# VectorE makes the neighbour mask graph by graph and sums each row in the same operation

## The chip, the cores and the metric

The kernel runs on one core of one Trainium2 chip. The metric is the device time of one execution in microseconds (us), lower is better. The engines of the core are TensorE (PE in the profile, its weight loads PEld), VectorE (DVE), ScalarE (ACT), GpSimd (POOL) and the sync engine that issues the transfers (SP).

## The reference

128 graphs of 128 nodes with 64 features go through one layer of message passing, a residual and a layer norm:

```
mask = (adj > 0.0)
W1a, W1b = W1[:F], W1[F:]
diff = x[:, :, None, :] - x[:, None, :, :]
h = relu((x @ W1a)[:, :, None, :] + diff @ W1b + b1)
hm = einsum('bjkh,bjk->bjh', h, mask)
deg = sum(mask, axis=-1)
out = layernorm(x + hm @ W2 + deg[..., None] * b2)
```

The mask keeps about a quarter of the neighbours. `deg`, the number of neighbours of each node, is used for the last term and also for the planning of the work.

## The kernel before

The 128 graphs are taken in 32 batches of G = 4. Two batches stand at each end of the program text, and a loop of 14 passes runs two batches per pass in between. For each graph the kernel does not visit all 128 neighbours of a node but only the real ones: each node's neighbours are numbered, and a one-hot matrix `pick` lets TensorE fetch the k-th neighbour's row for all nodes at once. Four such slots make a chunk; a graph has nine chunks, c = 0 to 8, held in three PSUM buffers `D`. ScalarE first writes the node's own term into a buffer (`D<-minus_u`, L425, "set" below), TensorE adds the neighbours (L943), and then the relu and the sum over slots are shared out: chunks 0, 3, 4, 6 and 8 are summed by VectorE into `run` (L691), chunk 2 by VectorE into `relu` (L708), chunks 1, 5 and 7 by ScalarE (L432), and GpSimd adds those up (L339, L345: two instructions each, back to back, then L347 and others). Nodes with more neighbours than eight chunks hold get extra "lanes" in chunk 7.

Each engine has its own instruction stream in a fixed order, and semaphores join them. Batch n also prepares batch n+1. In its first graph (gi = 0) VectorE does, between its sums: after chunk 2 `size_of_x` (L592); after chunk 3 `make_mask`, which waits for the transfer of the adjacency and for the last reader of the old mask; after chunk 5 `count_lanes` (degrees, then `above`, a comparison of each degree with 24 limits, then `lanes_b`, the number of lanes); after chunk 6 `power_of_two` (L598 to L610). On TensorE, after chunk 5 of that graph, `transpose_mask` (L832) waits for the mask; then come chunk 6, `transpose_size` (L893), chunks 7 and 8, `count_neighbours` (L837, L838), and `transpose_sum` (L917, L919), which waits for the first step of `power_of_two`. Chunk 0 of the next graph follows. On ScalarE the set of the next graph's chunk 0 waits for VectorE's sum of chunk 6 (they share a buffer); then follow the relu of chunk 7, the set of chunk 1 and `empty` (L456). VectorE's sum of the next graph's chunk 0 waits for `empty` and for TensorE's chunk 0.

`adj_in` is loaded two batches ahead by SP, which waits on `mask_done`. GpSimd's `scale_degrees` (L332) reads `degree` and adds one to `degree_done`; there are two `degree` tiles.

Of the kernel before, what the change touches and what calls it, by code (L numbers as in the profile page):

```python
# [9 lines left out]
ALU = mybir.AluOpType  # L10
ACT = mybir.ActivationFunctionType
AX = mybir.AxisListType


def wait(engine, semaphore, count):

    if not isinstance(count, int) or count > 0:
        engine.wait_ge(semaphore, count)


def gnn_layer(nc, x, adj, W1, b1, W2, b2, out):
# [10 lines left out]
    B, N, F = x.shape  # L32
# [3 lines left out]
    G = 4  # L36
# [31 lines left out]
    with ExitStack() as ctx:  # L68
        def sb(name, shape, dt):
            return ctx.enter_context(nc.sbuf_tensor(name, shape, dt))  # L70
# [4 lines left out]
        def sem(name):  # L75
            return ctx.enter_context(nc.semaphore(name))
# [29 lines left out]
        adj_in = [sb(f"adj_in{p}", [P, G, N], F32) for p in range(2)]  # L106
        x_in = [sb(f"x_in{p}", [P, G, F + 1], F32) for p in range(2)]
        mask = sb("mask", [P, G, N], BF16)
        mask_t = sb("mask_t", [P, G * N], BF16)
        slot = [sb(f"slot{p}", [P, CS, G * N], BF16) for p in range(2)]  # L110
        degree = [sb(f"degree{p}", [P, G], BF16) for p in range(2)]
# [71 lines left out]
        mask_done = sem("mask_done")  # L183
        mask_t_done = sem("mask_t_done")
        counted = sem("counted")
# [14 lines left out]
        degree_done = sem("degree_done")  # L200
# [23 lines left out]
        def for_batches(engine, batch):  # L224

            passes = (NB - 4) // 2
            for n in range(2):
                batch(n, n)
            with nc.Fori(0, passes, engines=bass.OrderedEngineSet([engine.engine]), hint_back_edge=True,
                         head_slot={engine.engine: 0}) as i:  # L230
                for p in range(2):
                    batch(2 * i + (p + 2), p)
            for n in range(2 + 2 * passes, NB):
                batch(n, n % 2)

        def among(first, index, count):

            return not isinstance(index, int) or index + first < count

        def known_above(index, least):  # L240
            return not isinstance(index, int) or index > least
# [8 lines left out]
        def landed(n, p):  # L250
            return 8 * (n - p) + 16
# [7 lines left out]
        @block.sync  # L259
        def _(sp):  # L260
            def load_adj(n, p):
                wait(sp, mask_done, n - 1)
                sp.dma_start(adj_in[p][:], adj[bass.ds(G * n, G)].rearrange("b j k -> j b k")).then_inc(adj_in_s[p], 16)

            def load_x(n, p):
                wait(sp, x_t_ready, G * (n - 1))
                sp.dma_start(x_in[p][:, :, 0:F], x[bass.ds(G * n, G)].rearrange("b j f -> j b f")).then_inc(x_in_s[p], 16)

            def store(b, q):
                sp.wait_ge(norm_done, b + 1)  # L270
                sp.dma_start(out[b], y[:, q]).then_inc(out_s[q], 16)

            load_adj(0, 0)
            sp.dma_start(w1a[:], W1[0:F]).then_inc(s_w, 16)
            sp.dma_start(w1b[:], W1[F:2 * F]).then_inc(s_w, 16)
            sp.dma_start(w_uv[F:F + 1, 0:H], b1.rearrange("(a h) -> a h", a=1)).then_inc(s_w, 16)
            load_x(0, 0)
            load_x(1, 1)
            sp.dma_start(w2_top[:], W2[0:HH]).then_inc(s_w, 16)
            sp.dma_start(w2_low[0:HH], W2[HH:H]).then_inc(s_w, 16)  # L280
            sp.dma_start(w2_low[HH:HH + 1], b2.rearrange("(a o) -> a o", a=1)).then_inc(s_w, 16)
            load_adj(1, 1)

            def batch(n, p):
                for gi in range(G):
                    b, q = G * n + gi, gi % 2
                    if gi == 3 and among(2, n, NB):
                        load_x(n + 2, p)
                    if gi == 0 and among(2, n, NB):
                        load_adj(n + 2, p)  # L290
                    if known_above(b, 1):
                        store(b - 2, q)

            for_batches(sp, batch)
            store(B - 2, 0)
            store(B - 1, 1)
            for q in range(2):
                sp.wait_ge(out_s[q], 8 * B)
# [262 lines left out]
        def _(dve):  # L561
# [53 lines left out]
                nc.vector.tensor_copy(scale[p][:], pv[:, 5 * G:7 * G]).then_inc(scale_done, 1)  # L615

            def make_mask(n, p):
                dve.wait_ge(adj_in_s[p], landed(n, p))
                wait(dve, mask_l_ready, n)
                nc.vector.tensor_scalar(mask[:], adj_in[p][:], 0.0, None, ALU.is_gt).then_inc(mask_done, 1)  # L620

            def count_lanes(n, p):

                dve.wait_ge(mask_done, n + 1)
                wait(dve, degree_done, n - 1)
                with nc.allow_low_precision(reason="whole numbers up to N"):
                    nc.vector.tensor_reduce(degree[p][:], mask[:], AX.X, ALU.add).then_inc(counted, 1)
                dve.wait_ge(counted, 3 * n + 1)
                nc.vector.tensor_tensor(above[:], degree[p][:].unsqueeze(2).to_broadcast([P, G, OC]), limits[:],  # L629
                                        ALU.is_gt).then_inc(counted, 1)  # L630
                dve.wait_ge(counted, 3 * n + 2)
                wait(dve, place_ready, n)
                with nc.allow_low_precision(reason="whole numbers up to OC"):
                    nc.vector.tensor_reduce(lanes_b[:], above[:], AX.X, ALU.add).then_inc(counted, 1)
# [115 lines left out]
            def beyond(b, q, p, gi):  # L750
# [7 lines left out]
                with nc.vector.Else():  # L758
                    nc.vector.sem_inc(o_step, OC + 1)
                    nc.vector.sem_inc(o_pick, OC)  # L760
                    nc.vector.sem_inc(o_acc, OC)

            make_mask(0, 0)
            count_lanes(0, 0)
            size_of_x(0, 0)
            power_of_two(0)
# [8 lines left out]
            def batch(n, p):  # L775
                later = among(1, n, NB)
                for gi in range(G):
                    b, q = G * n + gi, gi % 2
                    for c in range(C):
# [12 lines left out]
                        if later and (gi, c) == (0, 3):  # L792
                            make_mask(n + 1, 1 - p)
                        if later and (gi, c) == (0, 2):
                            size_of_x(n + 1, 1 - p)
                        if later and (gi, c) == (0, 5):
                            count_lanes(n + 1, 1 - p)
# [27 lines left out]
        def _(pe):  # L825
            def transpose_mask(n):
                wait(pe, z_done, G * (n - 1) - 1)
                if isinstance(n, int) and n == 1:
                    pe.wait_ge(w_ut_done, 1)
                pe.wait_ge(mask_done, n + 1)  # L830
                for g in range(G):
                    last = pe.matmul(pv[:, g * N:(g + 1) * N], mask[:, g], ident_b[:], start=True, stop=True)  # L832
                last.then_inc(mask_t_ready, 1)
# [5 lines left out]

            def sum_lanes(n, p):  # L840

                pe.wait_ge(counted, 3 * (n + 1))
                pe.wait_ge(slot_done, n + 1)
                wait(pe, z_done, G * (n - 1))
                if isinstance(n, int) and n == 1:
                    pe.wait_ge(centre_done, 1)
                pe.matmul(pv[:, 0:G], below_b[:], lanes_b[:], start=True, stop=True)
                pe.matmul(pv[:, G:2 * G], ident_b[:], lanes_b[:], start=True, stop=True)
                pe.matmul(pv[:, 2 * G:3 * G], ones_b[:], lanes_b[:], start=True, stop=True)
                pe.matmul(pv[:, 3 * G:4 * G], quarter_b[:], degree[p][:], start=True, stop=False)  # L850
                pe.matmul(pv[:, 3 * G:4 * G], ones_b[0:1], chunks_b[:], start=False, stop=True)
                pe.matmul(pv[:, 4 * G:5 * G], below_b[:], lanes_b[:], start=True, stop=False)
                pe.matmul(pv[:, 4 * G:5 * G], minus_b[:], lanes_b[:], start=False, stop=True)
                pe.wait_ge(top_done, 6 * (n + 1))
                pe.matmul(pv[:, 5 * G:7 * G], ones[0:G], scales[:], start=True, stop=True).then_inc(place_ready, 1)
# [163 lines left out]
            pe.matmul(pa[:, 0:2], ones[0:1], w_max[:], start=True, stop=True).then_inc(w_max_s, 1)  # L1019
            pe.wait_ge(w_max_s, 6)  # L1020
            transpose_mask(0)
            count_neighbours(0)
            transpose_size(0, -1)
            sum_lanes(0, 0)
            transpose_x(0, 0, 0, 0)
            project(0, 0)
# [3 lines left out]
            def batch(n, p):  # L1030
                later = among(1, n, NB)
                for gi in range(G):
# [4 lines left out]
                    for c in range(C):  # L1037
# [26 lines left out]
                        if later and (gi, c) == (0, 5):  # L1064
                            transpose_mask(n + 1)
# [4 lines left out]
                        if later and (gi, c) == (1, 4):  # L1070
                            sum_lanes(n + 1, 1 - p)
# [45 lines left out]
```

## Time and profile before

| | |
|---|---|
| median of 3 runs | 1506.4 us (1503.25 to 1507.24) |
| the profiled execution, its own time | 1510.68 us |
| its span, first to last instruction | 1508.9 us |
| PE busy | 91% of the span |
| DVE, ACT, POOL busy | 85%, 83%, 83% |
| mask (L620) | 32 instructions, 33.3 us |
| degree (L627) | 32 instructions, 21.4 us |
| above (L629) | 32 instructions, 26.5 us |

The busy shares are averages; all four engines are filled to over four fifths, so what matters is which of them the others wait for at a given place. A row of the timeline gives the start from the beginning of the span, the duration, the engine, the line, the operation with its tiles, and in brackets how long the engine sat idle before it and who released it. Rows of one engine can overlap by a few hundredths, so from start to next start is often a little less than the duration.

### The profile page before, as it was taken

The numbers are of one execution on the slowest core, as the hardware profiler recorded it, in microseconds if no ns is written. First come the engines' busy times: TensorE is split into PE (matmuls) and PEld (weight loads), VectorE is DVE, ScalarE is ACT, GpSimd is POOL, SyncE is SP. The second block draws the span as 40 slices with busy tenths as digits, with TensorE's granted clock in tenths as the row PEclk, the third lists the DMA queues.
The fourth block names the chain that finished last, engine by engine and source line by source line (L and its number), as shares of the span: only waits on it lengthen the run. The fifth ranks groups of instructions, "written<-read, shape, count | busy, mean of one in ns | idle before, by whom it ended". The sixth has DMA issues, their size and how long they took to land.

```text
span 1508.9 us, 43659 instructions
## 1 busy us (share of the span) xinstructions
PE 1367.2 (91%) x13327; PEld 1160.4 (77%) x13327; DVE 1279.6 (85%) x2134; ACT 1256.2 (83%) x2562; POOL 1249.9 (83%) x1229
## 2 busy tenths in 40 slices
PE   5899999999898999999999899998999989999897
PEld 3777778777777877778787787777777777787776
DVE  6998888988888988888988889888988888898884
ACT  4888888888888888888888888888888888888786
POOL 2888889888888888888888888888888888888786
PEclk9999999999999999999999999999999999999998
DMA  1000000000000000000000000000000000000000
GB/s 32 6 12 16 15 15 16 7 12 15 15 14 8 16 11 15 15 16 7 11 16 14 15 11 12 11 15 16 14 8 12 14 15 15 13 10 11 9 5 6
DMA packets 52778, 19.46 MB, mean 13 GB/s; under 512 B 36099, under 2 KB 52612, under 8 KB 52612
## 3 DMA queue, kind: packets, MB, share of 16 engines
q1 hardware_dynamic: 52612, 16.94, 4.5%
q8 instruction: 142, 2.33, 0.6%
q14 instruction: 24, 0.20, 0.0%
HBM read 12.73 MB, written 4.19 MB: 11 GB/s over the span
## 4 chain that ended last, share of the span: by engine, by line
PE 35%; ACT 25%; issue 19%; DVE 13%; POOL 6%; ACTq 1%; DVEq 0%; SPq 0%; POOLq 0%; DMA 0%
PE D L943 18%; ACT D L425 8%; ACT relu L432 7%; DVE run L691 5%; PE D L953 3%; PE pa L903 3%; ACT slot L405 3%; DVE pick L681 2%; POOL total L345 2%; PE pa L919 2%; DVE pick L669 2%; DVE above L629 1%; POOL half L347 1%; PE pv L929 1%; PE pv L928 1%
## 5 line engine op out<-in xcount | busy, mean ns | idle before, releaser
L943 PE MATMUL D<-uv,pick 128*128 128x192 f16 x8192 | 824.9, 246 | 58.4 <-ACT D L425 36.6
L943 PEld LDWEIGHTS D<-uv,pick 128*128 128x128 bf16 x8192 | 682.2, 98 | 172.1 <-issue 64.1
L425 ACT ACTIVATE D<-minus_u 128x768 f32<-128x768 f32 x640 | 519.8, 813 | 130.5 <-DVE relu L708 76.4
L691 DVE SCALAR_TENSOR_TENSOR run<-D,run 128x768 f32<-128x768 f32 x512 | 486.0, 949 | 42.4 <-PE D L943 39.9
L432 ACT ACTIVATE relu<-D 128x768 f32<-128x768 f32 x384 | 308.9, 805 | 85.3 <-PE D L943 77.3
L345 POOL TENSOR_TENSOR total<-total,relu 128x384 f32<-128x384 f32 x256 | 305.2, 1213 | 88.1 <-ACT relu L432 79.8
L339 POOL TENSOR_TENSOR total<-relu 128x384 f32<-128x384 f32 x256 | 269.1, 1072 | 59.9 <-DVE relu L708 49.3
L674 DVE TENSOR_SCALAR pick<-slot 128x2048 bf16<-128x2048 bf16 x256 | 247.7, 969 | 0.0
L691 DVE SCALAR_TENSOR_TENSOR run<-D,empty 128x768 f32<-128x768 f32 x128 | 122.2, 955 | 92.9 <-ACT empty L456 44.2
L352 POOL TENSOR_TENSOR half_l<-relu 128x384 f32<-128x384 f32 x128 | 128.3, 1002 | 58.5 <-ACT relu L432 58.4
L347 POOL TENSOR_TENSOR half<-total 128x384 f32<-128x384 f32 x128 | 162.9, 1273 | 10.0
L358 POOL TENSOR_TENSOR half<-half,run 128x384 f32<-128x384 f32 x128 | 154.3, 1205 | 0.0
L360 POOL TENSOR_TENSOR half<-half,run 128x384 f32<-128x384 f32 x128 | 142.7, 1115 | 10.0
L919 PE MATMUL pa<-lane_t,half_l 128*96 128x128 f32 x1024 | 147.6, 274 | 0.0
L708 DVE TENSOR_TENSOR relu<-D,minus_u 128x768 f32<-128x768 f32 x128 | 121.4, 949 | 13.7 <-PE D L953 13.7
L919 PEld LDWEIGHTS pa<-lane_t,half_l 128*96 128x96 f32 x1024 | 126.6, 164 | 0.1
L934 PE MATMUL D<-uv,lane 128*128 128x384 f16 x512 | 104.5, 326 | 19.0 <-DVE run L691 19.0
L903 PE MATMUL pa<-w_uv,x_t 65*128 65x384 f32 x256 | 108.1, 504 | 2.3 <-ACT x_t L437 2.3
L953 PE MATMUL D<-uv,pick 128*128 128x192 f16 x1024 | 106.1, 247 | 0.0
L362 POOL TENSOR_TENSOR acc<-half 128x192 f32<-128x192 f32 x128 | 86.9, 679 | 10.0
L953 PEld LDWEIGHTS D<-uv,pick 128*128 128x128 bf16 x1024 | 90.8, 100 | 1.6
L681 DVE TENSOR_TENSOR pick<-pick 128x2048 bf16<-128x2048 bf16 x64 | 91.4, 1428 | 0.1
(149 smaller groups left out, 1793.5 us busy)
## 6 DMA issues: line engine op xcount, KB each, us to landing
adj_in<-in_adj_dram SPq DMA_DIRECT2D x32, 256.0 KB, 2.8
x_in<-in_x_dram SPq DMA_DIRECT2D x32, 128.0 KB, 2.2
out_dram<-y SPq DMA_DIRECT2D x128, 32.0 KB, 1.5
w1a<-in_L_gnn_W_dram SPq DMA_DIRECT2D x1, 48.0 KB
w1b<-in_L_gnn_W_dram SPq DMA_DIRECT2D x1, 48.0 KB
w_top<-in_L_gnn_W_dram SPq DMA_DIRECT2D x1, 24.0 KB
w_low<-in_L_gnn_W_dram SPq DMA_DIRECT2D x1, 24.0 KB
w_uv<-in_L_gnn_b_dram SPq DMA_DIRECT2D x1, 0.8 KB
```

The lines of the kernel that those rows point to most:

```text
L339: nc.gpsimd.tensor_tensor(total[:, part], relu[:, 0, part], relu[:, NA, part], ALU.add).then_inc(added, 1)
L345: nc.gpsimd.tensor_tensor(total[:, part], total[:, part], relu[:, 1, part], ALU.add).then_inc(added, 1)
L347: nc.gpsimd.tensor_tensor(half[:], total[:, 0:2], total[:, 2:4], ALU.add).then_inc(added, 1)
L358: nc.gpsimd.tensor_tensor(half[:], half[:], run[q][:, 0:2], ALU.add).then_inc(added, 1)
L425: nc.scalar.activation(D[buffer(c)][:, :, 0:H], minus_u[q][:].unsqueeze(1).to_broadcast([P, CS, H]), ACT.Copy, scale=-1.0).then_inc(u_set, 1)
L432: nc.scalar.activation(relu[:, k], D[buffer(c)][:, :, 0:H], ACT.Relu).then_inc(relu_done, 1)
L674: nc.vector.tensor_scalar(pick[p][:, CS * c:CS * c + CS], slot[p][:], float(CS * GROUP[c] + 1), None, ALU.is_equal).then_inc(picked, 1)
L691: return nc.vector.scalar_tensor_tensor(out=run[q][:], in0=D[buffer(c)][:, :, 0:H], scalar=0.0, in1=with_, op0=ALU.max, op1=op)
L903: pe.matmul(pa[:, 0:2 * H], x_t[gi][:], w_uv[:], start=True, stop=True).then_inc(uv_ready, 1)
L919: last = pe.matmul(pa[0:HH, t * N:(t + 1) * N], half_l[q][:, s, t * HH:(t + 1) * HH], back, start=False, stop=s == 1, skip_group_check=True)
L943: last = pe.matmul(d[:, PER_BANK * k + s, 0:H], one_hot, uv[q][:, t, H:2 * H], start=False, stop=not alone and s == PER_BANK - 1 and t == ...
L953: last = pe.matmul(d[:, PER_BANK * k + s, 0:H], one_hot, uv[q][:, t, H:2 * H], start=s == 0 and t == 0, stop=s == PER_BANK - 1 and t == 1, ...
```

## The change

The mask of a batch was one VectorE instruction over 128x512 elements, and the degrees a second one, a reduction over the finished mask two places later in the stream. Now VectorE makes the mask in four instructions, one per graph and 128x128 each, and each also puts the sum of its rows into one column of `degree` (an accumulator output). The reduction and its wait go. `mask_done` counts four per batch, `counted` two per batch where it counted three, and the wait on `degree_done` moves from the reduction to the mask.

```
             def load_adj(n, p):
-                wait(sp, mask_done, n - 1)
+                wait(sp, mask_done, G * (n - 1))
...
             def make_mask(n, p):
                 dve.wait_ge(adj_in_s[p], landed(n, p))
                 wait(dve, mask_l_ready, n)
-                nc.vector.tensor_scalar(mask[:], adj_in[p][:], 0.0, None, ALU.is_gt).then_inc(mask_done, 1)
+                wait(dve, degree_done, n - 1)
+                for g in range(G):
+                    with nc.allow_low_precision(reason="whole numbers up to N"):
+                        nc.vector.tensor_scalar(mask[:, g], adj_in[p][:, g], 0.0, None, ALU.is_gt, ALU.add,
+                                                accum_out=degree[p][:, g:g + 1]).then_inc(mask_done, 1)
             def count_lanes(n, p):
-                dve.wait_ge(mask_done, n + 1)
-                wait(dve, degree_done, n - 1)
-                with nc.allow_low_precision(reason="whole numbers up to N"):
-                    nc.vector.tensor_reduce(degree[p][:], mask[:], AX.X, ALU.add).then_inc(counted, 1)
-                dve.wait_ge(counted, 3 * n + 1)
+                dve.wait_ge(mask_done, G * (n + 1))
                 nc.vector.tensor_tensor(above[:], degree[p][:].unsqueeze(2).to_broadcast([P, G, OC]), limits[:],
                                         ALU.is_gt).then_inc(counted, 1)
-                dve.wait_ge(counted, 3 * n + 2)
+                dve.wait_ge(counted, 2 * n + 1)
...
-                pe.wait_ge(mask_done, n + 1)
+                pe.wait_ge(mask_done, G * (n + 1))
...
-                pe.wait_ge(counted, 3 * (n + 1))
+                pe.wait_ge(counted, 2 * (n + 1))
```

On VectorE, in a batch of the loop, the stream of the first graph reads so before, from the size of x to the number of lanes:

```order
 L592 TENSOR_REDUCE pad<-x_in 128x4
 L695 REGISTER_ALU
 L701 ISA
 L691 SCALAR_TENSOR_TENSOR run<-D,run 128x768
 L620 TENSOR_SCALAR mask<-adj_in 128x512
 L695 REGISTER_ALU
 L701 REGISTER_ALU
 L691 SCALAR_TENSOR_TENSOR run<-D,run 128x768
 L624 REGISTER_ALU
 L627 TENSOR_REDUCE degree<-mask 128x4
 L628 REGISTER_ALU
 L629 TENSOR_TENSOR above<-degree,limits 128x96
```

And so after the change, at the same place:

```order
 L592 TENSOR_REDUCE pad<-x_in 128x4
 L696 REGISTER_ALU
 L702 ISA
 L692 SCALAR_TENSOR_TENSOR run<-D,run 128x768
 L624 TENSOR_SCALAR mask,degree<-adj_in 128x128 x4
 L696 REGISTER_ALU
 L702 REGISTER_ALU
 L692 SCALAR_TENSOR_TENSOR run<-D,run 128x768
 L629 ISA
 L630 TENSOR_TENSOR above<-degree,limits 128x96
 L632 ISA
 L635 TENSOR_REDUCE lanes_b<-above 128x4
```

The two `run<-D,run` rows are the sums of chunks 3 and 4. The mask stays between them, as four instructions; behind chunk 4 `above` is now the first instruction, where the reduction stood. The other engines' orders do not change.

## Rows read from the trace of the kernel before

**Rows 1.** Page, busy us and share of the span of each engine, with instruction counts.

```profile
PE 1367.2 (91%) x13327; PEld 1160.4 (77%) x13327; DVE 1279.6 (85%) x2134; ACT 1256.2 (83%) x2562; POOL 1249.9 (83%) x1229
```

**Rows 2.** Timeline, first graph of one batch (mask at 723.88), VectorE.

```profile
723.88 1.09 DVE L620 TENSOR_SCALAR mask<-adj_in 128x512 bf16<-128x512 f32 x1
724.90 0.94 DVE L691 SCALAR_TENSOR_TENSOR run<-D,run 128x768 f32<-128x768 f32 x1
725.77 0.67 DVE L627 TENSOR_REDUCE degree<-mask 128x4 bf16<-128x512 bf16 x1
726.47 1.06 DVE L629 TENSOR_TENSOR above<-degree,limits 128x96 f32<-128x96 bf16 x1
727.56 0.25 DVE L634 TENSOR_REDUCE lanes_b<-above 128x4 bf16<-128x96 f32 x1
727.74 0.96 DVE L691 SCALAR_TENSOR_TENSOR run<-D,run 128x768 f32<-128x768 f32 x1
...
731.62 0.96 DVE L691 SCALAR_TENSOR_TENSOR run<-D,empty 128x768 f32<-128x768 f32 x1 [0.95 <-ACT empty L456]
```

**Rows 3.** Timeline, same stretch, the other engines.

```profile
722.74 1.95 POOL L339 TENSOR_TENSOR total<-relu 128x384 f32<-128x384 f32 x2 [0.58 <-DVE relu L708]
...
725.03 0.40 PE L832 MATMUL pv<-ident_b,mask 128*128 128x128 bf16 x4 [0.45 <-DVE mask L620]
...
725.46 1.95 POOL L345 TENSOR_TENSOR total<-total,relu 128x384 f32<-128x384 f32 x2 [0.77 <-ACT relu L432]
...
728.74 0.81 ACT L425 ACTIVATE D<-minus_u 128x768 f32<-128x768 f32 x1 [1.27 <-DVE run L691]
```

**Rows 4.** One line's instructions: ns min/median/max, first and last start.

```profile
L620 DVE TENSOR_SCALAR mask<-adj_in x32: 408/1092/1103, 12.0 to 1413.3; 128x512 bf16<-128x512 f32 x32
```

**Rows 5.** The same view for above.

```profile
L629 DVE TENSOR_TENSOR above<-degree,limits x32: 257/1055/1061, 13.1 to 1415.9; 128x96 f32<-128x96 bf16 x32
```

**Rows 6.** Groups by line and shape, above: busy us, mean ns, idle before.

```profile
L629 DVE TENSOR_TENSOR above<-degree,limits 128x96 f32<-128x96 bf16 x32 | 26.5, 829 | 1.1
```

**Rows 7.** Timeline, first graph of the next batch (mask at 770.37).

```profile
771.52 0.40 PE L832 MATMUL pv<-ident_b,mask 128*128 128x128 bf16 x4 [0.42 <-DVE mask L620]
...
772.02 2.06 POOL L345 TENSOR_TENSOR total<-total,relu 128x384 f32<-128x384 f32 x2 [0.83 <-ACT relu L432]
...
772.96 0.26 DVE L629 TENSOR_TENSOR above<-degree,limits 128x96 f32<-128x96 bf16 x1
...
773.44 0.96 DVE L691 SCALAR_TENSOR_TENSOR run<-D,run 128x768 f32<-128x768 f32 x1
...
776.31 1.49 PE L943 MATMUL D<-uv,pick 128*128 128x192 f16 x16
...
777.34 0.96 DVE L691 SCALAR_TENSOR_TENSOR run<-D,empty 128x768 f32<-128x768 f32 x1 [0.98 <-ACT empty L456]
```

**Rows 8.** Timeline, masks of four batches, for the time from batch to batch.

```profile
770.37 1.10 DVE L620 TENSOR_SCALAR mask<-adj_in 128x512 bf16<-128x512 f32 x1
...
815.28 1.09 DVE L620 TENSOR_SCALAR mask<-adj_in 128x512 bf16<-128x512 f32 x1
...
861.91 1.10 DVE L620 TENSOR_SCALAR mask<-adj_in 128x512 bf16<-128x512 f32 x1
...
907.53 1.09 DVE L620 TENSOR_SCALAR mask<-adj_in 128x512 bf16<-128x512 f32 x1
```

**Rows 9.** Windows: length, busy us of PE, PEld, DVE, ACT, POOL; clock; DMA.

```profile
725.03:730.58 5.55, 4.88 (x46) 3.91 (x46) 5.38 (x13) 4.21 (x10) 3.10 (x4) 1.00 0.01 3
771.52:776.31 4.79, 4.79 (x46) 4.01 (x46) 4.62 (x13) 4.32 (x10) 3.25 (x4) 1.00 0.00 0
```

**Rows 10.** Timeline, a VectorE instruction issued during the first of two GpSimd ones.

```profile
700.57 2.41 POOL L339 TENSOR_TENSOR total<-relu 128x384 f32<-128x384 f32 x2
...
700.81 1.32 DVE L674 TENSOR_SCALAR pick<-slot 128x2048 bf16<-128x2048 bf16 x1
```

**Rows 11.** Timeline, ScalarE's accumulator read and two small VectorE instructions.

```profile
726.93 0.21 ACT L471 ACTIVATION_READ_ACCUMULATOR scrap<-z 128x1 f32 x1
...
729.22 0.14 DVE L603 TENSOR_SCALAR up_x<-top_x 4x1 int32<-4x1 int32 x1
729.29 0.13 DVE L605 TENSOR_SCALAR down_x<-top_x 4x1 int32<-4x1 int32 x1
```

## The prediction

> **What bounds the kernel now.** The page says little by itself: four engines are busy 83 to 91% of the span [rows 1], so each limits somewhere. I went to the timeline of the stretch that the change touches, the first graph of a batch. There VectorE sets the pace. From the mask at 723.88 to the sum of chunk 6, which ends at 728.70, its rows follow each other without a gap [rows 2]. ScalarE, which must set the next graph's chunk 0 in the buffer that this sum frees, stands idle for 1.27 us and starts at 728.74, just behind it [rows 3]. That set, the relu of chunk 7, the next set and `empty` lead to VectorE's first sum of the next graph, 7.74 us after the mask's start [rows 2]. So time saved between mask and chunk 6 is time on the path.
>
> Two rows in that chain are longer than their work. The mask takes 1.09 us in most batches, but 0.41 where it was fastest [rows 4]. `above` takes 1.055 in most, but 0.257 at least [rows 5]. In both slow cases a GpSimd instruction was under way: of the two under L339, 0.98 us each, the second ends at 724.69 and the mask 0.28 later; of the two under L345 the second starts at 726.44, 0.03 before `above`, ends at 727.41, and `above` ends 0.12 after that [rows 2, 3]. The two engines exclude each other for such operands.
>
> The next batch shows what the path is worth without that wait. GpSimd's pair came 0.08 us later against the mask (1.65 us after it, not 1.58), `above` got in first, and took 0.26 [rows 7]. Chunk 6 began 3.07 us after the mask and not 3.86, and the next graph 6.97 us after it and not 7.74 [rows 2, 7, 8]. From that mask to the next one 44.91 us passed; the same half of the loop, with `above` blocked, took 45.62 (861.91 to 907.53) [rows 8]. So 0.8 us less before chunk 6 made the batch 0.71 to 0.77 shorter; I take 0.74. How often was it blocked? The mean of 829 ns between 257 and 1055 [rows 5, 6] means 23 of 32; the other 9 are 8 masks made ahead in batches and the one at the start.
>
> What stops the gain there is TensorE. In the free batch, from the mask's transposition (771.52) to the next graph's chunk 0 (776.31), it is busy all 4.79 us; in the blocked one it is busy 4.88 of 5.55 [rows 9]. That unbroken run begins with a wait for the mask (0.42 to 0.45 us idle before L832) [rows 3, 7]. So once `above` is free, the end of the mask decides.
>
> **The change, step by step.**
>
> *The reduction goes.* It costs 0.70 us from its start to that of `above` [rows 2], and `above` now only waits for the mask, long done. So `above` is issued behind chunk 4, 1.89 us after the mask plus what the mask grows. In the blocked batch that falls in the first of GpSimd's two instructions (1.58 to 2.55 after the mask) instead of the second. It will then wait for the first and, I expect, go in between. For that there is a row: a `pick` issued at 700.81, 0.24 us after a GpSimd pair began, ended at 702.13; the pair took 2.41 instead of 1.95 [rows 3, 10]. Had GpSimd kept its turn, the pick could not have ended before 702.52. So `above` ends about 2.55 + 0.12 = 2.67 after the mask, `lanes_b` follows and chunk 6 starts near 2.9, a little before the 3.07 of the free batch. All batches become free ones, and TensorE sets the end.
>
> *Four masks for one.* The trace has no VectorE accumulator. The bare 128-column part: reductions at one element per cycle took 0.67 for 512 columns and 0.25 for 96, that is 1.0 ns per column, so 128 columns make a row of 0.28; rows here start 0.07 before the last one ends, so 0.21 from start to start [rows 2]. I take one element per cycle, no faster, as the lower rate. If the sum is read out by a small instruction of its own, as ScalarE's is [rows 11], the nearest VectorE price is that of two small unlinked instructions, 0.07 from start to start and 0.14 a row [rows 11]. A graph then takes 0.28, and the fourth sum stands at 3 x 0.28 + 0.21 + 0.14 = 1.19 us against 1.09. Bounds: nothing for the readout gives 4 x 0.21 + 0.07 = 0.91; a full row of 0.28 and ScalarE's 0.21 with no overlap give 4 x 0.49 = 1.96. I take 1.19, as unlinked VectorE rows overlap wherever the trace shows them. The mask then ends 0.10 later than now; TensorE's transposition, which waits for it, and all behind it are 0.10 later. This form, I assume, does not wait for GpSimd: its elements go one at a time, which is how reductions run, and the reduction (0.67 at 725.77, inside GpSimd's first instruction) was not held [rows 2, 3].
>
> The Trainium skill (SBUF — State Buffer, "Who interferes with whom") says that `tensor_scalar` contends with GpSimd in its two-port modes, and that the form which writes out its accumulator is not among those that enter them. No run here shows that yet; it is the assumption just made.
>
> The Trainium skill also speaks against cutting one instruction into four (VectorE: DVE Perf Modes, on the TRN2 errata: a fixed latency per instruction, many small tiles pay it each, tile to 512 elements or more). By its 58 cycles plus the elements at 0.96 GHz, an estimate from that page, four masks and four one-element readouts are 4 x (0.19 + 0.06) = 1.0 us, near my 1.19.
>
> *Waits.* `degree_done`, moved ahead of the mask, was reached a batch earlier; behind it nothing new queues. The semaphores that count to other numbers cost nothing: TensorE and SP waited for the whole mask before. SP's load of `adj_in` is two batches ahead.
>
> *The start.* The first mask, unblocked at 0.41 [rows 4], grows to 1.19, and all behind it in the start waits for its transposition: +0.8 once.
>
> *The sum.* 23 blocked batches x (0.74 - 0.10) = -14.7; 8 free ones x 0.10 = +0.8; start +0.8: -13.1 us. The profiled execution took 1510.68, so 1497.6 in it; it was 4.3 above the median of the runs, from which 1506.4 - 13.1 = **1493**.
>
> **The rivals.**
>
> *Cheaper masks* (0.91): 0.18 earlier than now, 31 x 0.28 = 8.7 less than my sum, 1484. Against it: a readout must take some time.
>
> *Dearer masks*, 1.4 to 1.6 us: the delay of 0.3 to 0.5 comes off every batch, 31 x 0.3 = 9.3 to 15.5 of the 17.0, and at the start 1.0 to 1.2: 1500 to 1506.
>
> *The readout stalls the pipe* (the slower side): 1.96. Chunk 4 starts 1.96 and `above` 2.83 after the mask, inside GpSimd's second instruction, so chunk 6 stays at 3.86; TensorE's run puts the next graph at 6.97 + 0.87 = 7.84. 23 x 0.10 + 8 x 0.87 + 1.5 = +10.8: 1517. It decides from a mask that ends at 1.6, that is 0.4 us per graph: there 31 x 0.5 eats 17.0 less the start. For it: ScalarE's readout is 0.21. Against: that engine's other rows are longer too, and VectorE's small ones are 0.14.
>
> *The masks still wait for GpSimd*: held 0.81 (to 724.69 [rows 3]) and then 1.19, ending at 2.0; nearly as before, 1517.
>
> *GpSimd keeps its turn between its two instructions*: `above` ends where it did, the 23 batches gain nothing and the 8 free ones become blocked: 8 x 0.77 + 0.8 = +7, 1513. The pick in rows 10 speaks against it.
>
> **How the numbers follow.** Forecast 0.62 (own range 1488 to 1498); cheaper 0.06; dearer 0.14; stalled readout 0.09; masks held 0.04; GpSimd keeps its turn 0.05. A measurement of this kernel can tell about 0.3%, 4.5 us, from no change. Below 1501.9 lie the first two and over half of the dearer: 0.76; the rest of the dearer with some of the last three's smaller sizes 0.10; slower 0.14. The range runs from 1484 to 1503, which leaves the slower three and the last of the dearer outside.
>
> **What the profile after would show.** Four mask rows per batch near 0.28, each with a readout, the fourth ending 1.1 to 1.3 us after the first's start; no degree row; `above` starting about 0.87 after chunk 4's start, with a row of some 0.6 to 0.8 in most batches, and chunk 6 near 3.0 after the mask; GpSimd's L345 pairs longer than 1.95; the next graph's first sum near 7.1 after the mask; TensorE without a gap from the mask's transposition to it. I am wrong if the fourth mask ends after 1.6, if `above` ends with GpSimd's second instruction, or if batches that become 0.7 shorter here give it back at the loop's end.

## The result and the profile after

The changed kernel takes 1483.0 us in the median (1481.9 to 1483.5, 4 runs) against 1506.4 us (1503.3 to 1507.2, 4 runs): the ratio is 0.984, 95% interval 0.983 to 0.986, or 23.4 us less. The forecast was 13 us less, 1493 with a range from 1484: the sign and much of the mechanism held, the size did not. The profiled executions differ by 27.2 us in span (1508.9 and 1481.7). Of that 3.8 us lie behind the last mask (95.6 us from its start to the end before, 91.8 after); the run with the reduction done twice, below, has the old wait of `above` in every batch and also takes 91.8 there, so these 3.8 us do not come from that wait.

The page of the changed kernel, busy time and instructions of each engine, answers to [rows 1]:

```profile
PE 1364.6 (92%) x13327; PEld 1163.2 (79%) x13327; DVE 1257.3 (85%) x2326; ACT 1255.7 (85%) x2562; POOL 1247.6 (84%) x1229
```

VectorE has 192 instructions more (128 masks and 128 readouts for 32 masks and 32 reductions) and is busy 22.3 us less. The view of the mask's line (ns min/median/max, first and last start) answers to [rows 4]:

```profile
L624 DVE TENSOR_SCALAR_CACHE_REDUCE mask<-adj_in x128: 266/274/286, 11.5 to 1390.5; 128x128 bf16<-128x128 f32 x128
L624 DVE DVE_READ_ACCUMULATOR mask<-adj_in x128: 75/80/89, 11.7 to 1390.7; 128x1 bf16 x128
```

The timeline of a batch of the changed kernel, first graph, answers to [rows 2, 3]:

```profile
712.55 0.27 DVE L624 TENSOR_SCALAR_CACHE_REDUCE mask<-adj_in 128x128 bf16<-128x128 f32 x1
712.75 0.08 DVE L624 DVE_READ_ACCUMULATOR mask<-adj_in 128x1 bf16 x1
712.75 0.27 DVE L624 TENSOR_SCALAR_CACHE_REDUCE mask<-adj_in 128x128 bf16<-128x128 f32 x1
...
713.37 0.08 DVE L624 DVE_READ_ACCUMULATOR mask<-adj_in 128x1 bf16 x1
713.37 0.94 DVE L692 SCALAR_TENSOR_TENSOR run<-D,run 128x768 f32<-128x768 f32 x1
...
713.50 0.40 PE L833 MATMUL pv<-ident_b,mask 128*128 128x128 bf16 x4 [0.26 <-DVE mask L624]
...
714.12 1.98 POOL L345 TENSOR_TENSOR total<-total,relu 128x384 f32<-128x384 f32 x2 [0.76 <-ACT relu L432]
...
714.24 1.00 DVE L630 TENSOR_TENSOR above<-degree,limits 128x96 f32<-128x96 bf16 x1
...
715.27 0.25 DVE L635 TENSOR_REDUCE lanes_b<-above 128x4 bf16<-128x96 f32 x1
...
715.45 0.96 DVE L692 SCALAR_TENSOR_TENSOR run<-D,run 128x768 f32<-128x768 f32 x1
...
716.40 0.26 DVE L598 TENSOR_REDUCE most_x<-pa 4x1 f32<-4x128 f32 x1
716.45 0.81 ACT L425 ACTIVATE D<-minus_u 128x768 f32<-128x768 f32 x1 [0.32 <-DVE run L692]
...
716.87 0.16 PEld L918 LDWEIGHTS pa<-ident,acc 128*97 128x97 f32 x1 [0.17 <-issue]
...
718.26 1.49 PE L944 MATMUL D<-uv,pick 128*128 128x192 f16 x16
...
718.77 0.44 ACT L456 ACTIVATE empty<-minus_u,fewer 128x192 f32<-128x192 f32 x1
...
719.29 0.96 DVE L692 SCALAR_TENSOR_TENSOR run<-D,empty 128x768 f32<-128x768 f32 x1 [0.92 <-ACT empty L456]
```

The fourth mask's readout ends 0.90 us after the first mask's start, where the one mask ended at 1.09: each mask starts 0.21 after the last one, and the readout starts together with the next mask and takes no place of its own. No mask row waits for GpSimd. `above` is issued 1.69 after the mask, 0.12 into GpSimd's pair, and ends at 2.69, just behind the first of the two instructions (2.55): it goes in between, and its row of 1.00 is mostly that wait. Chunk 6 starts at 2.90 (before: 3.86), ScalarE's wait for it is 0.32 (before: 1.27), and the next graph starts at 6.74 (before: 7.74). From batch to batch:

```profile
758.15 0.27 DVE L624 TENSOR_SCALAR_CACHE_REDUCE mask<-adj_in 128x128 bf16<-128x128 f32 x1
...
802.83 0.27 DVE L624 TENSOR_SCALAR_CACHE_REDUCE mask<-adj_in 128x128 bf16<-128x128 f32 x1
```

712.55 to 758.15 is 45.60 us, where 723.88 to 770.37 was 46.49; 758.15 to 802.83 is 44.68, where that half of the loop took 45.62 blocked and 44.91 free [rows 2, 8]. So a blocked batch gained about 0.92 here, and a free one, which was to lose 0.10, gained 0.23. Over the whole trace, from the first mask to the last, 22 blocked batches became 20.8 us shorter (0.95 each; behind the last blocked one no mask follows), the 8 free ones 2.4 us (0.48 and 0.76 of it in the two ahead of the loop), and the start 0.2 us longer (first mask to second 23.55 before, 23.77 after): 23.0 us in all.

### The profile page after: what moved, and what is told of

Read it like the earlier page. It is cut to its first block, busy times and chain, and to the rows that moved or that the text cites. A ratio compares the mean times of both kernels' runs of the same rounds, so it can differ in the third digit from the quotient of the medians.

```text
span 1481.7 us, 43765 instructions
## 1 busy us (share of the span) xinstructions
PE 1364.6 (92%) x13327; PEld 1163.2 (79%) x13327; DVE 1257.3 (85%) x2326; ACT 1255.7 (85%) x2562; POOL 1247.6 (84%) x1229
## 4 chain that ended last, share of the span: by engine, by line
PE 37%; ACT 27%; issue 17%; POOL 9%; DVE 8%; ACTq 1%; DVEq 0%; SPq 0%; POOLq 0%; DMA 0%
PE D L944 20%; ACT D L425 9%; ACT relu L432 9%; POOL total L345 4%; PE pa L904 3%; PE D L954 3%; ACT slot L405 3%; DVE run L692 3%; POOL half L347 3%; DVE pick L682 2%; PE pa L920 2%; DVE pick L670 2%; DVE relu L709 1%; PE pv L930 1%; PE pv L929 1%
## 5 line engine op out<-in xcount | busy, mean ns | idle before, releaser
L345 POOL TENSOR_TENSOR total<-total,relu 128x384 f32<-128x384 f32 x256 | 295.7, 1175 | 86.8 <-ACT relu L432 78.7
L675 DVE TENSOR_SCALAR pick<-slot 128x2048 bf16<-128x2048 bf16 x256 | 242.9, 950 | 0.0
L347 POOL TENSOR_TENSOR half<-total 128x384 f32<-128x384 f32 x128 | 170.3, 1331 | 10.1
L682 DVE TENSOR_TENSOR pick<-pick 128x2048 bf16<-128x2048 bf16 x64 | 98.9, 1546 | 0.1
```

Of the source, the lines that this page charges most:

```text
L345: nc.gpsimd.tensor_tensor(total[:, part], total[:, part], relu[:, 1, part], ALU.add).then_inc(added, 1)
L347: nc.gpsimd.tensor_tensor(half[:], total[:, 0:2], total[:, 2:4], ALU.add).then_inc(added, 1)
L675: nc.vector.tensor_scalar(pick[p][:, CS * c:CS * c + CS], slot[p][:], float(CS * GROUP[c] + 1), None, ALU.is_equal).then_inc(picked, 1)
```

## The experiments

Two accounts fit the 23.4 us. *Place*: what counts is when chunk 6 starts, and that hangs on `above` being issued before GpSimd's second instruction. *Work*: 0.70 us of reduction per batch was taken from the busiest place, 31 x 0.70 = 21.7. All edits are against the changed kernel unless said otherwise; "before" in a comparison is the kernel before on the same chip.

**The reduction kept.** The masks' sums go to a spare tile, and the reduction is back behind chunk 4.

```
-                 accum_out=degree[p][:, g:g + 1]).then_inc(mask_done, 1)
+                 accum_out=spare[:, g:g + 1]).then_inc(mask_done, 1)
...
+                 nc.vector.tensor_reduce(degree[p][:], mask[:], AX.X, ALU.add).then_inc(counted, 1)
```

> The four masks stay, their sums go to a spare tile that nobody reads, and the old reduction (0.70 us) is back behind chunk 4. Theory 'place' (the gain comes from the mask ending 0.2 us sooner, unheld by GpSimd, and from the comparison `above` being issued before the second of GpSimd's two instructions): the reduction starts 1.69 and `above` about 2.40 after the mask, still before GpSimd's second one at 2.55, so chunk 6 stays at 2.9 and the time stays at 1483 to 1485. Theory 'work' (the gain is the VectorE time that was taken out, 31 x 0.70 = 21.7 us): it goes back to 1500 to 1505.

1484.2 us (0.985 of before, 0.984 to 0.987). Its timeline, in the batch whose mask starts at 713.69:

```profile
715.27 1.98 POOL L346 TENSOR_TENSOR total<-total,relu 128x384 f32<-128x384 f32 x2 [0.76 <-ACT relu L433]
715.38 0.67 DVE L632 TENSOR_REDUCE degree<-mask 128x4 bf16<-128x512 bf16 x1
...
716.09 0.29 DVE L634 TENSOR_TENSOR above<-degree,limits 128x96 f32<-128x96 bf16 x1
...
716.60 0.96 DVE L696 SCALAR_TENSOR_TENSOR run<-D,run 128x768 f32<-128x768 f32 x1
```

`above` now comes 0.70 later, at 2.40, waits 0.03 instead of 0.74, and chunk 6 starts at 2.91 as in the change. The reduction fits whole into a wait. Account *work* has fallen: with the earlier mask in place, taking the reduction out was worth some 1 us of the 23, and the intervals of the two ratios overlap. The reverse, the reduction gone and the mask as before, was not run; `above` would then be issued at about 1.89 [rows 2], ahead of GpSimd's second instruction too.

**The reduction done twice.** The same with one more.

```
+                 nc.vector.tensor_reduce(spare[:], mask[:], AX.X, ALU.add)
                  nc.vector.tensor_reduce(degree[p][:], mask[:], AX.X, ALU.add).then_inc(counted, 1)
```

> As the run with the reduction kept, with the reduction done twice (the first into the spare tile), 0.6 to 0.7 us more on VectorE. Theory 'place': `above` is now issued about 3.0 after the mask, inside GpSimd's second instruction (2.55 to 3.52), waits for its end, and chunk 6 begins near 3.85 as before the change: 0.95 us per batch, 1508 to 1513. Theory 'work': one reduction more than the run with it kept, 1520 to 1526 or 21 us above that run, whatever it is.

1512.5 us (1.004 of before, 1.003 to 1.005). Mask at 726.36:

```profile
727.93 1.96 POOL L346 TENSOR_TENSOR total<-total,relu 128x384 f32<-128x384 f32 x2 [0.76 <-ACT relu L433]
...
729.35 0.66 DVE L635 TENSOR_TENSOR above<-degree,limits 128x96 f32<-128x96 bf16 x1
...
730.22 0.96 DVE L697 SCALAR_TENSOR_TENSOR run<-D,run 128x768 f32<-128x768 f32 x1
...
734.07 0.96 DVE L697 SCALAR_TENSOR_TENSOR run<-D,empty 128x768 f32<-128x768 f32 x1 [0.93 <-ACT empty L457]
```

Another 0.6 us of VectorE per batch costs 28 us, because `above` at 2.99 falls into GpSimd's second instruction and chunk 6 starts at 3.86 again. The first reduction cost some 1 us and the second 28: the price is a step at the moment GpSimd takes its second turn.

**The readout priced.** One small VectorE instruction behind each mask, to give the readout the price of the prediction.

```
                  accum_out=degree[p][:, g:g + 1]).then_inc(mask_done, 1)
+                 nc.vector.tensor_scalar(spare[:, g:g + 1], node[:], 1.0, None, ALU.mult)
```

> The changed kernel with one small VectorE instruction (128x1) behind each of the four masks: the price of 0.07 us that the prediction gave to the readout of each sum, which the trace shows to be hidden. The mask then ends near 1.18 instead of 0.90. If TensorE's unbroken run from the mask's transposition sets the end, as predicted, the next graph starts near 7.05 instead of 6.78: 31 x 0.27 = 8.4 us more, 1490 to 1493, the predicted time. If the mask's end is not what counts (chunk 6 sets the end, and it waits for GpSimd until 2.55 anyway), nothing changes: 1483 to 1485.

1484.9 us (0.986, 0.984 to 0.987). Mask at 714.01:

```profile
715.01 0.08 DVE L625 DVE_READ_ACCUMULATOR mask<-adj_in 128x1 bf16 x1
...
715.15 0.40 PE L835 MATMUL pv<-ident_b,mask 128*128 128x128 bf16 x4 [0.45 <-DVE mask L625]
...
716.91 0.96 DVE L694 SCALAR_TENSOR_TENSOR run<-D,run 128x768 f32<-128x768 f32 x1
...
720.80 0.96 DVE L694 SCALAR_TENSOR_TENSOR run<-D,empty 128x768 f32<-128x768 f32 x1 [0.96 <-ACT empty L457]
```

The mask ends at 1.08, as late as the one mask of the kernel before, and TensorE's wait for it is back at 0.45. Still chunk 6 starts at 2.90, the next graph at 6.79, and the time moved 2 us at most. Between 0.90 and 1.08 the mask's end did not decide.

**Four masks without the sum** and the reduction kept: the split alone.

```
-                 nc.vector.tensor_scalar(mask[:, g], adj_in[p][:, g], 0.0, None, ALU.is_gt, ALU.add,
-                                         accum_out=degree[p][:, g:g + 1]).then_inc(mask_done, 1)
+                 nc.vector.tensor_scalar(mask[:, g], adj_in[p][:, g], 0.0, None, ALU.is_gt).then_inc(mask_done, 1)
...
+                 nc.vector.tensor_reduce(degree[p][:], mask[:], AX.X, ALU.add).then_inc(counted, 1)
```

> Four masks without the sum, and the reduction back: the split alone. If the form with the sum is what keeps the mask from waiting for GpSimd, these four wait as the one mask did: the first until 0.81, then three more of about 0.14 to 0.2 each, so the mask ends at 1.4 to 1.7, chunk 4 starts near 1.4, the reduction near 2.3 and `above` near 3.0, inside GpSimd's second instruction: 1506 to 1515. If splitting alone does it, the mask ends near 0.9 and the time is 1483 to 1486.

1513.5 us (1.005, 1.003 to 1.007). Mask at 726.93:

```profile
725.78 1.95 POOL L339 TENSOR_TENSOR total<-relu 128x384 f32<-128x384 f32 x2 [0.58 <-DVE relu L710]
...
726.93 1.29 DVE L622 TENSOR_SCALAR mask<-adj_in 128x128 bf16<-128x128 f32 x4
...
729.72 0.86 DVE L631 TENSOR_TENSOR above<-degree,limits 128x96 f32<-128x96 bf16 x1
```

Four masks of this form need 1.29 us, since the first waits until GpSimd's second instruction ends (727.73). `above` comes at 2.79, into the next second turn. Splitting without the sum costs 7 us; the form with the sum is what is not held.

**One wide mask with a sum**: the kernel before, with only the form of the mask changed (one sum per partition over all four graphs, into a spare tile).

```
-                nc.vector.tensor_scalar(mask[:], adj_in[p][:], 0.0, None, ALU.is_gt).then_inc(mask_done, 1)
+                nc.vector.tensor_scalar(mask[:].rearrange("p g j -> p (g j)"), adj_in[p][:].rearrange("p g j -> p (g j)"),
+                                        0.0, None, ALU.is_gt, ALU.add, accum_out=spare[:]).then_inc(mask_done, 1)
```

> One mask instruction over 512 columns again, but in the form with the sum (one sum per partition over all four graphs, into a spare tile nobody reads), and the old reduction back. The form alone is changed against the kernel before. If that form is what frees the mask of GpSimd, it takes about 0.67 us, ends near 0.7 after its start, chunk 4 starts near 0.6, the reduction near 1.5, `above` near 2.2 and waits for GpSimd's first instruction (to 2.55), chunk 6 at 2.9. Theory 'chunk 6 sets' (the next graph starts 3.84 us after chunk 6's start, whatever the mask does): same time as the change, 1482 to 1485. Theory 'TensorE sets' (the prediction: its run from the mask's transposition): 0.2 us earlier per batch, 1476 to 1478.

1486.5 us (0.985, 0.984 to 0.987; that chip's kernel before 1507.2). Mask at 713.46:

```profile
713.46 0.67 DVE L621 TENSOR_SCALAR_CACHE_REDUCE mask<-adj_in 128x512 bf16<-128x512 f32 x1
714.06 0.07 DVE L621 DVE_READ_ACCUMULATOR mask<-adj_in 128x1 f32 x1
...
715.40 0.30 PE L895 MATMUL pa<-ident,pad 128*128 128x128 f32 x1 [0.15 <-ACT uv L450]
...
716.37 0.96 DVE L693 SCALAR_TENSOR_TENSOR run<-D,run 128x768 f32<-128x768 f32 x1
```

A sum that nobody reads takes 20.7 us off the kernel before: 0.67 us in the slower form that does not wait is less than 1.09 in the faster one (0.41 where it ran free [rows 4]) that does. The mask ends 0.23 sooner than in the change and nothing is gained by it: TensorE then waits at `transpose_size` for ScalarE (`uv`, L450) until 1.94, the time at which it got there in the change too (714.49 - 712.55). The theory 'TensorE sets' had asked for 1476 to 1478.

**Chunk 6 late**: four small instructions between `lanes_b` and chunk 6.

```
                     nc.vector.tensor_reduce(lanes_b[:], above[:], AX.X, ALU.add).then_inc(counted, 1)
+                for g in range(G):
+                    nc.vector.tensor_scalar(spare[:, g:g + 1], node[:], 1.0, None, ALU.mult)
```

> The changed kernel with four small VectorE instructions (0.05 us each, as in the run with the readout priced) between the number of lanes and chunk 6; mask and GpSimd as they were. Theory 'chunk 6 sets': chunk 6 and the next graph 0.2 us later in each batch, 31 x 0.2 = 6 us more, 1488 to 1491. Theory 'TensorE sets': hidden, 1482 to 1485.

1490.4 us (0.988, 0.987 to 0.990), 7.4 us above the change's first measurement, 6.4 above its second. Mask at 716.64:

```profile
719.77 0.95 DVE L695 SCALAR_TENSOR_TENSOR run<-D,run 128x768 f32<-128x768 f32 x1
...
723.60 0.96 DVE L695 SCALAR_TENSOR_TENSOR run<-D,empty 128x768 f32<-128x768 f32 x1 [0.92 <-ACT empty L457]
```

Chunk 6 at 3.13 and the next graph at 6.96, 0.23 and 0.22 later: 31 x 0.22 = 6.8. Chunk 6, with what hangs on it, sets, 3.83 us ahead.

**The lanes unheld**: `above` and `lanes_b` replaced by four compares with a sum.

```
-                nc.vector.tensor_tensor(above[:], degree[p][:].unsqueeze(2).to_broadcast([P, G, OC]), limits[:],
-                                        ALU.is_gt).then_inc(counted, 1)
-                nc.vector.tensor_reduce(lanes_b[:], above[:], AX.X, ALU.add).then_inc(counted, 1)
+                for g in range(G):
+                    nc.vector.tensor_scalar(above[:, g], limits[:, g], degree[p][:, g:g + 1], None, ALU.is_lt, ALU.add,
+                                            accum_out=lanes_b[:, g:g + 1]).then_inc(counted, 1)
```

> The changed kernel with `above` and `lanes_b` (two SBUF inputs, held by GpSimd until 2.55) replaced by four compares, one per graph, with the degree as scalar operand and the sum as accumulator output, the form of the new mask. If this form is not held by GpSimd, the lanes are known near 2.2 after the mask and chunk 6 starts at 2.2 to 2.3 instead of 2.9. Theory 'chunk 6 sets': the next graph starts earlier by up to 0.6, until TensorE's or ScalarE's own run (ScalarE is free from 3.65, so `empty` not before 5.95) stops it: 0.25 to 0.4 per batch, 1471 to 1476. Theory 'TensorE sets': 1481 to 1484. If the form is held too: 1483 or a little more.

1481.5 us (0.982, 0.981 to 0.984). Mask at 712.14:

```profile
714.30 0.23 DVE L633 TENSOR_SCALAR_CACHE_REDUCE above<-limits,degree 128x24 f32<-128x24 f32 x1
714.46 0.08 DVE L633 DVE_READ_ACCUMULATOR above<-limits,degree 128x1 bf16 x1
714.46 0.95 DVE L691 SCALAR_TENSOR_TENSOR run<-D,run 128x768 f32<-128x768 f32 x1
...
718.74 0.96 DVE L691 SCALAR_TENSOR_TENSOR run<-D,empty 128x768 f32<-128x768 f32 x1 [0.94 <-PE D L943]
```

The compares run inside GpSimd's first instruction, unheld, and chunk 6 starts at 2.32. But the next graph starts only 0.14 sooner, at 6.60, 5.64 after the mask's transposition, and the row now names TensorE's chunk 0 as its releaser. My 1471 to 1476 was wrong: here TensorE's run from the transposition does set the end, so close behind chunk 6 that only 2 us were left to take.

**Wide mask and lanes unheld** together, the reduction kept:

> The wide mask with the reduction kept, and the lanes counted as in the run with the lanes unheld: the mask ends near 0.7, the reduction runs 1.5 to 2.1, lanes near 2.6, chunk 6 at 2.6. Theory 'chunk 6 sets': 0.3 us per batch earlier than the change, 1473 to 1476. Theory 'TensorE sets': 0.2 earlier through the mask, 1476 to 1478. Against the run with the lanes unheld: later chunk 6, earlier mask, so whichever of the two is faster tells which end binds.

1482.5 us (0.983, 0.982 to 0.985). Mask at 711.35:

```profile
714.17 0.95 DVE L692 SCALAR_TENSOR_TENSOR run<-D,run 128x768 f32<-128x768 f32 x1
...
718.05 0.96 DVE L692 SCALAR_TENSOR_TENSOR run<-D,empty 128x768 f32<-128x768 f32 x1 [0.96 <-ACT empty L457]
```

No better than the last one: both expected times were missed. The mask ends at 0.68, but behind the reduction the compares are issued at 2.18, and chunk 6 starts at 2.82 where I had expected 2.6, only 0.08 ahead of the change. The next graph follows at 6.70, 3.88 later: chunk 6 sets again, and 31 x 0.08 = 2.5 us was all there was to gain.

**Only the lanes unheld**: the compares of the run with the lanes unheld, in the kernel before, with mask and reduction as they were.

> The kernel before with one edit: `above` and `lanes_b` replaced by the four compares that GpSimd does not hold (0.16 us each from start to start); mask and reduction as before. Theory 'place': the lanes are known about 3.2 after the mask instead of 3.85 in the blocked batches, chunk 6 starts there and the next graph 0.65 earlier: 23 x 0.65 less, 8 x 0.15 more in the batches that were free: 1491 to 1494, though VectorE does 0.2 us more work per batch. Theory 'work': 1507 to 1513.

1492.0 us (0.989, 0.988 to 0.991). Mask at 717.28, held as ever:

```profile
720.50 0.95 DVE L690 SCALAR_TENSOR_TENSOR run<-D,run 128x768 f32<-128x768 f32 x1
...
724.33 0.96 DVE L690 SCALAR_TENSOR_TENSOR run<-D,empty 128x768 f32<-128x768 f32 x1 [0.92 <-ACT empty L456]
```

Chunk 6 at 3.22, the next graph at 7.05, 3.83 later. This removes GpSimd's hold on `above` by another road, with more VectorE instructions and the reduction in place, and gains two thirds of what the change gains.

**The mask late**: three small instructions behind each mask.

```
                  accum_out=degree[p][:, g:g + 1]).then_inc(mask_done, 1)
+                 for k in range(3):
+                     nc.vector.tensor_scalar(spare[:, 3 * g + k:3 * g + k + 1], node[:], 1.0, None, ALU.mult)
```

> The changed kernel with three small VectorE instructions behind each mask (0.06 each): the mask ends near 1.5, chunk 4 starts near 1.57, `above` is issued near 2.44, still before GpSimd's second instruction, so chunk 6 starts at 2.9 as in the change. If only chunk 6 sets: 1483 to 1486. If TensorE's run takes over once its wait for the mask is longer than its wait for ScalarE (the transposition at 1.55 instead of 0.95, the transposes near 5.0 instead of 4.5): 0.35 to 0.4 per batch, 1493 to 1497.

1494.3 us (0.991, 0.990 to 0.993). Mask at 719.34:

```profile
720.84 0.40 PE L836 MATMUL pv<-ident_b,mask 128*128 128x128 bf16 x4 [0.81 <-DVE mask L625]
...
722.25 0.96 DVE L695 SCALAR_TENSOR_TENSOR run<-D,run 128x768 f32<-128x768 f32 x1
...
726.50 0.96 DVE L695 SCALAR_TENSOR_TENSOR run<-D,empty 128x768 f32<-128x768 f32 x1 [1.30 <-PE D L947]
```

Chunk 6 is where it was in the change (2.91), yet the next graph starts at 7.16, 5.66 after the mask's transposition. Here the mask's end does decide.

**The change and the lanes unheld, on one chip:**

> The changed kernel again, beside the next one on the same chip: 1482 to 1484.

> The kernel with the lanes unheld again, beside the change on the same chip: TensorE's chunk 0 stops its gain, so 0.05 to 0.14 us per batch, 1.5 to 4 us under the change. If the two differ by less than 1 us, there is no gain that can be told.

1484.1 us (1482.5 to 1485.2, five runs) and 1481.8 (1480.8 to 1482.0, five runs); before 1507.8. Against before the ratios are 0.984 (0.983 to 0.986) and 0.983 (0.981 to 0.984). The intervals overlap, the single times do not: the lanes unheld are some 2 us, 0.16%, faster than the change, as in the earlier run.

## Why the prediction was wrong, point by point

**VectorE sets the pace, and `above` behind GpSimd's second instruction is the loss: right.** Undoing that alone by other means gained 15.7 us, and bringing it back cost 28.

**"That set, the relu of chunk 7, the next set and `empty` lead to VectorE's first sum": not the path that ends last.** The rows name `empty` as the releaser, as the prediction did, but a sum that waits for several is put down to the one that ended last by the profile. Over the 28 batches of the loop, before and after, `empty` ends between 0.06 and 0.57 us ahead of the sum; the sum starts 1.03 or 1.04 after TensorE's chunk 0 in all of them: 776.31 to 777.34 before in the free one [rows 7], 718.26 to 719.29 after, and in the blocked one 731.62 [rows 2] after

```profile
730.58 1.49 PE L943 MATMUL D<-uv,pick 128*128 128x192 f16 x16
```

Chunk 6 reaches TensorE through `most_x`, the first step of `power_of_two` behind it: after the change `most_x` ends at 716.66, `transpose_sum` (L918) loads its first weights 0.21 later, and chunk 0 starts 1.39 after that. From the start of chunk 6 this makes 1.21 + 0.21 + 1.39 + 1.03 = 3.84 us. It is read from the rows; no run moved chunk 6 without `most_x`.

**`above` goes in between GpSimd's two instructions: right.** The rival that GpSimd keeps its turn is out: 2.69 for the predicted 2.67, chunk 6 at 2.90 for "near 2.9".

**The form with the sum is not held by GpSimd: right.** The plain form, split or whole, is held (1.29, 1.09), the form with the sum is not (0.90 in four, 0.67 in one). The Trainium skill's statement (SBUF — State Buffer, "Who interferes with whom") that this form stays out of the two-port modes agrees with these rows. The Trainium skill's advice to tile to 512 elements or more (VectorE: DVE Perf Modes, on the TRN2 errata) agrees in direction: four masks end at 0.90 where one ends at 0.67, but the runs show the 0.23 between them to be free.

**"What stops the gain there is TensorE ... the end of the mask decides": wrong, and this is the step that failed.** In the free batch I saw TensorE busy all 4.79 us [rows 9] and took its start, the mask, for what set the next graph. But the free batch's next graph (6.97) followed its chunk 6 (3.07) by 3.90, and the runs show 3.83 to 3.88 in the batches shown where chunk 6 sets: 2.90 to 6.74, 3.13 to 6.96, 3.22 to 7.05, 3.86 to 7.71, 2.82 to 6.70. TensorE's own floor is 5.66 after the mask's transposition (7.16 - 1.50; 6.60 - 0.96 = 5.64 with the lanes unheld, 5.80 in the other half of the loop). In the free batch that gives 1.15 + 5.66 = 6.81, not 6.97. TensorE's run there only looked unbroken: its weight loads, which overlap the matmuls, stood idle ahead of `transpose_sum` and of chunk 0. In the batches given above of the runs with the lanes unheld (mask at 712.14) and with the mask late (719.34) they do not, at either place.

```profile
774.91 0.16 PEld L917 LDWEIGHTS pa<-ident,acc 128*97 128x97 f32 x1 [0.15 <-issue]
...
776.30 1.27 PEld L943 LDWEIGHTS D<-uv,pick 128*128 128x128 bf16 x16 [0.17 <-issue]
```

So I capped the gain of a blocked batch at what the free one showed (0.74), though I had worked out chunk 6 at 2.9, earlier than the free batch's 3.07; from it follows 2.90 + 3.84 = 6.74, the measured value. And I charged every later mask in full to the batch.

**The readout at 0.07: mis-sized.** It starts together with the next mask, so the four end at 0.90, my lower bound, not 1.19. By itself this was the smaller error. The run with the readout priced puts the mask at 1.08 and loses 1 to 2 us; at 1.19 the floor above gives, as an estimate, 1.25 + 5.66 = 6.91 against 6.74 to 6.84, so about 0.1 per batch, 3 to 4 us, where the forecast, against an end of 0.90, took 31 x 0.29 = 9.

**The sum.** Blocked: 23 x 0.64 = 14.7 predicted, 20.8 found (22 x 0.95). Free: 8 x 0.10 = 0.8 lost predicted, 2.4 gained. Start: +0.8 predicted, +0.2 found. The time is within 1 us of the rival "cheaper masks" (1484), whose mask end of 0.91 was also the true one; but its way of getting there, through the end of the mask, was not, so its nearness is luck.

**The end of the loop** gives nothing back: 45.60 and 44.68 us hold in both halves.

**Taking the reduction out** I called 0.70 us on the path. It turned out to be a lever only: with the earlier mask it changes the time by some 1 us.

**The stalled readout and the held masks** did not occur. The break-even that I gave, a mask end at 1.6, was not measured; at 1.45 the kernel is still 13.5 us faster than before.

What stays open: why the two halves of the loop differ (45.60 and 44.68 after; the difference arises in the last graph of the batch, where VectorE's first sum waits 2.59 us in the one and 0.90 in the other), and the 3.8 us at the end of the profiled execution of before.

## What to carry to other kernels

When two engines exclude each other, the price of an instruction can hang on when it is issued more than on how long it takes: look for the other engine's turns in the timeline and see into which one the instruction falls; a slower form that does not have to wait can be the faster one. To say what will set the end, do not go by the named releaser or by a full row of busy time alone: measure the distance from each candidate in several batches, and take the one that stays constant. An engine's own run gives a second floor. Work both floors out and take the later one before pricing a delay.

## What the runs showed of the hardware that I had not expected

The readout of VectorE's accumulator (0.08 us a row) starts together with the next instruction, so that a mask with its sum over 128 columns costs 0.21 from start to start; ScalarE's readout is 0.21 [rows 11]. And `above`, going in between, hardly delays GpSimd: the pair takes 1.98 instead of 1.95.
